# Moving GpSimd's array products to VectorE and ScalarE, with four changes of order in a fused mLSTM, attention and expert kernel

**Profile.** The page is one execution under the profiler, slowest core; times in us unless marked ns, Lnnn a source line. Parts: engine busy times, 40 slices in busy tenths (PEclk is TensorE's granted clock), DMA queues, the critical chain, the costliest instruction groups (busy, mean ns, idle before and its releaser), DMA issues.

```text
span 634.5 us, 12684 instructions
## 1 busy us (share of the span) xinstructions
PE 524.8 (83%) x3340; PEld 408.7 (64%) x3371; DVE 459.9 (72%) x1467; ACT 366.4 (58%) x924; POOL 280.8 (44%) x289
## 2 busy tenths in 40 slices
PE   5568999999988998998899999554589999999840
PEld 4444666767657666667567666343389999999840
DVE  7634668686778879879968877698776677776626
ACT  5165768577675686776665755543355555555520
POOL 7711025214242252752653726664765444444430
PEclk9568999999999999999999979665699999999985
DMA  6000000000000000000000502300332222222229
GB/s 168 34 2 0 1 0 1 2 1 0 1 2 0 1 2 6 30 1 14 22 1 14 150 5 43 128 30 22 79 92 74 64 60 65 64 60 66 67 76 323
DMA packets 34575, 28.08 MB, mean 44 GB/s; under 512 B 6824, under 2 KB 30266, under 8 KB 34529
## 3 DMA queue, kind: packets, MB, share of 16 engines
q1 hardware_dynamic: 24288, 16.45, 9.5%
q0 software_dynamic: 4352, 8.47, 3.7%
q10 hardware_dynamic: 5888, 2.62, 1.4%
HBM read 16.36 MB, written 11.67 MB: 44 GB/s over the span
## 4 chain that ended last, share of the span: by engine, by line
PE 44%; DVE 23%; issue 9%; ACT 8%; DMA 7%; POOL 4%; DVEq 2%; SPq 1%; another core or an unknown queue 1%; POOLq 0%; ACTq 0%
PE pO L1199 6%; PE pS L936 4%; PE pO L955 4%; PE pS L1186 3%; DVE x_tok L1487 3%; PE pA L1186 3%; PE pG L867 3%; ACT w L566 2%; PE pG L897 2%; PE pO L945 2%; DVE cacc L1323 2%; DMA expert_out<-yT,vext 2%; DMA ktok<-expert_out 2%; DVE PT L1382 2%; POOL expert_rows L1983 2%
## 5 line engine op out<-in xcount | busy, mean ns | idle before, releaser
L955 PEld LDWEIGHTS pO<-vext,PT 128*128 128x128 f32 x512 | 64.4, 194 | 23.3 <-DVE PT L1382 15.6
L955 PE MATMUL pO<-vext,PT 128*128 128x33 f32 x512 | 65.2, 272 | 6.0 <-DVE PT L1382 6.0
L936 PE MATMUL pS<-w,xact 128*128 128x512 f32 x128 | 66.9, 605 | 1.7
L790 ACT ACTIVATE sz<-pA,b1f 128x128 f32<-128x128 f32 x144 | 41.2, 368 | 40.7 <-PE pA L1186 40.7
L1975 POOL TENSOR_TENSOR var<-var,mhalf 128x16 f32<-128x16 f32 x16 | 49.1, 3073 | 28.9 <-DVE var L1414 28.9
L1975 POOL TENSOR_TENSOR rs<-rs,mhalf 128x4 f32<-128x4 f32 x16 | 16.4, 1024 | 102.5 <-DVE rs L1500 53.5
L1983 POOL DMA_INDIRECT expert_rows<-xrow,slot x48 | 49.2, 1026 | 25.0 <-issue 11.8
L790 ACT ACTIVATE sx<-pS,b1f 128x128 f32<-128x128 f32 x144 | 41.2, 367 | 32.5 <-PE pS L1186 31.7
L591 ACT ACTIVATE D<-pA 128x512 f32<-128x512 f32 x64 | 38.1, 595 | 34.3 <-remote 19.0
L2041 POOL DMA_INDIRECT expert_out<-yT,vext x36 | 35.4, 984 | 46.3 <-DVE yT L1812 45.4
L1382 DVE TENSOR_TENSOR PT<-pS,D 128x512 f32<-128x512 f32 x64 | 44.0, 687 | 9.7 <-ACT D L591 7.1
(11 more groups left out here) (348 smaller groups left out, 1381.8 us busy)
## 6 DMA issues: line engine op xcount, KB each, us to landing
vs<-expert_rows SPq DMA_DIRECT2D x36, 65.0 KB, 1.9
vext<-expert_rows SPq DMA_DIRECT2D x36, 65.0 KB, 1.8
x_tok<-in_x SPq DMA_DIRECT2D x8, 256.0 KB, 5.4
w<-in_L_ffn_W SPq DMA_DIRECT2D x8, 256.0 KB, 4.6
w<-in_L_ffn_W SPq DMA_DIRECT2D x1, 2048.0 KB, 10.3
xT<-expert_out SPq DMA_DIRECT2D x4, 512.0 KB, 5.3
out<-x_tok ACTq DMA_DIRECT2D x8, 256.0 KB, 6.6
expert_rows<-xrow,slot POOLq DMA_INDIRECT x48, 2.5
```

Source lines behind the costliest of these rows:

```text
L790: nc.scalar.activation(hidT[u % 2][:, k, :], bank[:, ROWS * (k % 2):ROWS * (k % 2 + 1)], ACT.Gelu, bias=b1f[:, u % WBUFS, k:k + 1]).then_i ...
L936: mm(pS[n % 2][:, :], xact2[t % 2][:, f, b, :], qbd2[t % 2][:, f, b].rearrange("p h i -> p (h i)"), start=True, stop=True).then_inc(sem("s ...
L955: last = mm(pO[b // 2][:, o:o + DE], PT[:, n % 2, h, :], vext2[t % 2][:, b, HPH * f + h, :], start=False, stop=True, skip_group_check=True)
```

**Old kernel.**

| what | value |
|---|---|
| median of three runs | 638.35 us (637.18 to 638.94) |
| profiled execution, its own time | 636.3 us |
| its span in the profile | 634.5 us |
| busy PE / DVE / ACT / POOL | 524.8 / 459.9 / 366.4 / 280.8 us |
| mean granted TensorE clock, 0-30 / 30-60 / 60-100 / 100-300 us | 0.76 / 0.73 / 0.96 / 1.00 |
| mean granted TensorE clock, 380-420 / 420-470 / 470-570 us | 0.80 / 0.61 / 1.00 |
| a pair of key projections (L878) at 204.87 us, step 3 | 0.24 us |

**Reference program.**

```python
x = x + mlstm(group_norm(x))          # causal over 1024 positions, 8 heads of 32
t = tokens(x)
t = t + causal_attend(layer_norm(t))  # softmax prefix mean, scores from one tanh layer
t = t + moe_ffn(layer_norm(t))        # 8 experts, top 2, hidden 512, gelu

def mlstm(x):                         # the parts that the change touches
    x_m, z = split(x @ W_up.T)
    x_act  = silu(causal_conv4(x_m))
    q, k   = blockdiag(Wq, x_act), blockdiag(Wk, x_act)
    v      = blockdiag(Wv, x_m)
    ig, fg = gates([q, k, v])
    Cmat   = (q @ k.T / sqrt(32)) * D(ig, cumsum(log_sigmoid(fg)))   # causal
    h      = head_norm(Cmat @ v / (max(|Cmat.sum|, exp(-m)) + eps))
    return ((h + skip * x_act) * silu(z)) @ W_down.T
```

**Change tried.** GpSimd made three array products in each step: the values scaled by the gates (`values_scaled`, 128 x 1056), the masked state (`masked_state`, 128 x 1056), and the skip term (`skipped`, two of 128 x 512). The first two go to VectorE, behind a step's first weighing and ahead of the gate columns; the skip term goes to ScalarE, ahead of the exponential of head 6. GpSimd keeps the small powers and the indirect transfers. With it come four changes of order or filling: in a step, the value product of head 2 stands ahead of the first projection of the next step, and the last projection ahead of the second transpose of heads and of head 5 (and the ring likewise); TensorE gets three matmuls of no use ahead of the first up-projections and four behind them; the routing output of the last step stands behind the first two expert tiles' inputs; the last scatter is spread over more of the first round.

```diff
@@ -82,8 +82,8 @@
     KV = ["k0", "v0", "k1", "v1", "k2", "v2", "k3", "v3"]
     STEP = [("score", -3), ("st0", 0), ("st1", 0), ("hnT", -2),
             ("st2", 0), ("st3", 0), ("k0", 1), ("v0", 1), ("count", -4), ("y0", -1),
-            ("k1", 1), ("v1", 1), ("k2", 1), ("v2", 1), ("y1", -1),
-            ("k3", 1), ("v3", 1), ("gateT", 1), ("q0", 1), ("q1", 1),
+            ("k1", 1), ("v1", 1), ("k2", 1), ("v2", 1), ("k3", 1), ("v3", 1), ("y1", -1),
+            ("gateT", 1), ("q0", 1), ("q1", 1),
             ("xm0", 3), ("down0", -1), ("down1", -1), ("tT", -3), ("xm1", 3), ("uq0", 1), ("uq1", 1), ("gtok", 1),
             ("z0", 0), ("z1", 0), ("fc", -2), ("logit", -3)]
 
@@ -510,6 +510,13 @@
                     act.wait_ge(sem("conv_done"), 2 * t + f + 1)
                     nc.scalar.activation(xact2[t % 2][:, f], cacc[:, f], ACT.Silu).then_inc(sem("xact_ready"), 1)
 
+            def skipped(t):
+                act.wait_ge(sem("xact_ready"), 2 * t + 2)
+                after(act, "y_ready", 2 * t)
+                for f in range(HALVES):
+                    nc.scalar.activation(sx[:, f], xact2[t % 2][:, f], ACT.Copy, scale=vecs[:, 2, f:f + 1]
+                                         ).then_inc(sem("sx_ready" if f else "waits_apart"), 1)
+
             def silu_z(t):
                 after(act, "y_ready", 2 * t)
                 for f in range(HALVES):
@@ -720,6 +727,7 @@
                     q_copy(t + 1)
                     q_diagonal(t + 1, 0)
                 if now:
+                    skipped(t)
                     exps(t, 6)
                 if t + 3 < T:
                     xm_copy(t + 3, 0)
@@ -1035,11 +1043,19 @@
                                       start=(f == 0), stop=(f == 1))
                     last.then_inc(written, 1)
 
+            def warm_up(bank, n):
+
+                for _ in range(n):
+                    mm(bank[:, :], wupT[:, 0, :], wupT[:, :, :].rearrange("p o c -> p (o c)"), start=True, stop=True)
+
+            taken(pe, None, "wup")
+            warm_up(pA[1], 3)
             pe.wait_ge(sem("xn_ready"), B)
             pe.wait_ge(sem("tables_made"), 1)
             pe.wait_ge(sem("pool_tables_made"), 1)
             up(0, 0, ("xm0", "xm1"))
             up(1, 0, ("xm0", "xm1"))
+            warm_up(pA[1], 4)
             for b in range(B):
                 qkv(0, b)
             gate_rows(0)
@@ -1073,9 +1089,10 @@
                 if nxt:
                     state(t, 2)
                     state(t, 3)
+                if now:
+                    values(t, 2)
+                if nxt:
                     qkv(t + 1, 0)
-                if now:
-                    values(t, 2)
                 if four:
                     counts(t - 4)
                 if one:
@@ -1087,12 +1104,13 @@
                     qkv(t + 1, 2)
                 if now:
                     values(t, 3)
+                if nxt:
+                    qkv(t + 1, 3)
                 if one:
                     turn_heads(t - 1, 1)
                 if now:
                     head(t, 5)
                 if nxt:
-                    qkv(t + 1, 3)
                     gate_rows(t + 1)
                 if now:
                     from_state(t, 1)
@@ -1392,6 +1410,23 @@
                                            bank[:, f * HPH * DE:(f + 1) * HPH * DE], ALU.mult, ALU.add
                                            ).then_inc(*((read, 1) if f else (sem("state_part"), 1)))
 
+            def masked_state(t):
+                taken(dve, t, "st3")
+                dve.wait_ge(sem("state_used"), 2 * t + 2)
+                v.tensor_tensor(KVm[:, :, :], KV[:, :, :],
+                                bc(headmask[:, :, :].rearrange("p h d -> p (h d)"), 1, HALVES * B),
+                                ALU.mult).then_inc(sem("state_ready"), 1)
+
+            def values_scaled(t):
+                dve.wait_ge(sem("gscale_ready"), t + 1)
+                taken(dve, t, "v3")
+                if t > 0:
+                    filled(dve, t - 1, "st3")
+                w = gtok2[t % 2][:, 0].rearrange("p b h -> p (b h)")
+                v.tensor_tensor(vs[:, :, :, :].rearrange("p b h d -> p (b h) d"),
+                                vext2[t % 2][:, :, :, :].rearrange("p b h d -> p (b h) d"), bc(w, 2, DE), ALU.mult
+                                ).then_inc(sem("vs_ready"), 1)
+
             def norm_a(t, f):
 
                 o = osb[:, f]
@@ -1596,6 +1631,8 @@
                 one, two, three, four = 0 <= t - 1 < T, 0 <= t - 2 < T, 0 <= t - 3 < T, 0 <= t - 4 < T
                 if now:
                     weigh(t, 0)
+                if nxt:
+                    values_scaled(t)
                 if t == 0:
                     conv(1, 0)
                     halo(2, 0)
@@ -1658,6 +1695,7 @@
                 if one:
                     residual(t - 1)
                 if nxt:
+                    masked_state(t)
                     gate_cols(t + 1)
                 if t + 2 < T:
                     conv(t + 2, 1)
@@ -1782,7 +1820,6 @@
             places(7)
             taken(dve, T - 1, "count")
             v.tensor_copy(tailrow[:, :], offs[0:1, :]).then_inc(sem("tails_known"), 1)
-            places_out(7)
 
             def inputs(r, u, e):
 
@@ -1847,6 +1884,7 @@
             dve.wait_ge(sem("b2_loaded"), 16)
             for u in range(2):
                 inputs(0, u, dve.value_load(packs0[0:1, 2 * ROUNDS + u:2 * ROUNDS + u + 1], min_val=0, max_val=E - 1))
+            places_out(7)
             round_(0, True)
             with dve.Fori(1, ROUNDS - 1) as r:
                 round_(r, True)
@@ -1946,40 +1984,16 @@
             select(weave[:, PACKS - 1:PACKS], [[0, 1]], ALU.not_equal, 1.0, 1 - MOE_TILES, 1
                    ).then_inc(sem("late_tables_made"), 1)
 
-            def values_scaled(t):
-                pool.wait_ge(sem("gscale_ready"), t + 1)
-                taken(pool, t, "v3")
-                if t > 0:
-                    filled(pool, t - 1, "st3")
-                w = gtok2[t % 2][:, 0].rearrange("p b h -> p (b h)")
-                g.tensor_tensor(vs[:, :, :, :].rearrange("p b h d -> p (b h) d"),
-                                vext2[t % 2][:, :, :, :].rearrange("p b h d -> p (b h) d"), bc(w, 2, DE), ALU.mult
-                                ).then_inc(sem("vs_ready"), 1)
-
-            def skipped(t):
-                pool.wait_ge(sem("xact_ready"), 2 * t + 2)
-                after(pool, "y_ready", 2 * t)
-                for f in range(HALVES):
-                    g.tensor_scalar(sx[:, f], xact2[t % 2][:, f], vecs[:, 2, f:f + 1], 0.0, ALU.mult, ALU.add
-                                    ).then_inc(sem("sx_ready" if f else "waits_apart"), 1)
-
-            def masked_state(t):
-                taken(pool, t, "st3")
-                pool.wait_ge(sem("state_used"), 2 * t + 2)
-                g.tensor_tensor(KVm[:, :, :], KV[:, :, :],
-                                bc(headmask[:, :, :].rearrange("p h d -> p (h d)"), 1, HALVES * B),
-                                ALU.mult).then_inc(sem("state_ready"), 1)
-
             def rsqrt(ap, n, ready, count, done):
                 pool.wait_ge(sem(ready), count)
                 g.tensor_tensor(ap, ap, mhalf[:, 0:n], ALU.pow).then_inc(sem(done), 1)
 
-            def scatter(s, choices):
+            def scatter(s, choices, batches=range(B)):
                 pool.wait_ge(sem("slots_ready"), s + 1)
                 pool.wait_ge(sem("row_part"), 2 * (s + 1))
                 pool.wait_ge(sem("rows_scaled_out"), B * (s + 1))
                 for k in choices:
-                    for b in range(B):
+                    for b in batches:
                         g.indirect_dma_start(
                             xs, bass.IndirectOffsetOnAxis(slots[side(s)][:, k, b:b + 1].bitcast(U32), 0),
                             xrows[side(s)][:, b, k, :], None
@@ -1996,8 +2010,6 @@
             def step(t):
                 now, nxt = t < T, t + 1 < T
                 one, three, four = 0 <= t - 1 < T, 0 <= t - 3 < T, 0 <= t - 4 < T
-                if nxt:
-                    values_scaled(t)
                 if one:
                     head_rstd(t - 1, 1)
                 if three:
@@ -2006,12 +2018,8 @@
                     scatter(t - 4, (0,))
                 if three:
                     row_scale(t - 3)
-                if nxt:
-                    masked_state(t)
                 if four:
                     scatter(t - 4, (1,))
-                if now:
-                    skipped(t)
                 if one:
                     rsqrt(rs1[:, :], B, "var1_ready", t, "rs1_ready")
                 if now:
@@ -2044,8 +2052,12 @@
                     ).then_inc(sem(f"y_sent{u}"), 16)
 
             for u in range(UNROLL):
-                if u % 2 == 0 and u < 4:
-                    scatter(7, (u // 2,))
+                if u == 0:
+                    scatter(7, (0,))
+                if u == 3:
+                    scatter(7, (1,), (0, 1))
```

(5 more changed lines are left out.)

**Estimate beforehand.** TensorE was taken to set the pace in the eight middle steps, some 44 us each. The terms -6 + 2 + 5 - 3 - 2.5 - 2 summed to -6.5 us, giving 632 us, between 623 and 642.

**After the run.** The edit cost 0.9% of the run time.

The changed kernel took 642.89 us (median of 12 runs, 641.38 to 647.33), the kernel before 637.76 us beside it (12 runs, 634.21 to 640.0). The ratio is 1.009, with a 95% interval of 1.0064 to 1.0116: slower by 0.9%. The profiled execution took 641.65 us, its span is 639.9 us.

A forecast was written before the change was run, and what follows sets the result against it.

The forecast's parts named there:

- The order of TensorE's work: TensorE, steps 0 to 6: value product earlier and last projection brought forward save about 6 of 10.1 us of waits.
- The skip products on ScalarE: ScalarE, path to the sixth head and the copy TensorE awaits: two products, 0.60 us each; 5 of 9.6 us charged.
- The two products on VectorE: VectorE, before score copy and gate columns: two products, 1.3 us each, placed where it idles; 2 us charged over seven steps.
- The warming matmuls: First projections, at 0.48 us a pair on the lower clock instead of 0.24: warm-up should return 3 us.
- The last routing output later: Kernel's end: routing output from 454.17 holds the first expert tile until 457.91; placing it later should return 2.5 us.
- The last scatter spread: Kernel's end: spreading the last scatter should return 2 us.
- The rival that I named: Steps: ScalarE's 9.6 us and VectorE's 7 x 2.6 us land mostly on the path, 644 us; slower given 0.20.

**Why the prediction was wrong.**

The forecast was 632 us, between 623 and 642, and faster; the kernel took 642.89 us, 0.9% slower than before. **The main cause is the placing of two things in the steps, and not the work that was moved.** With the skip products two instructions later on ScalarE and with TensorE's old order, all else as changed, the kernel took 634.4 us, 0.38% faster than before (ratio 0.9962, 0.9938 to 0.9987). In the traces, the stretch from the first product from the state in step 0 to that in step 7 took 300.7 us before, 309.4 after, and 300.9 with the two undone.

- **The order of TensorE's work, forecast as -6 us: this step failed.** I counted two waits, 5.6 us for VectorE's state update and 4.5 us for ScalarE's gate copy, and took 6 of their 10.1 us as gained; a new wait I put at nothing. Both waits did go. But the ring has two banks, and in its new order the second transpose of heads takes the bank of the last key projection, which ScalarE empties, in steps 4 to 6, only behind 1.71 us of router rows, the output copy and the squares. The new wait is 7.7 us in all, 0.7 us in each of steps 1 to 3 and 1.8 to 1.9 in each of steps 4 to 6, and it stands ahead of head 5 and the gate rows. With the old order put back alone the median was 639.9 us, 3.0 us less, with intervals that overlap, and the trace of the steps was 5.5 us shorter. Put back on top of the later skip products it was worth 6.3 us (640.66 to 634.4), and 6.5 in the traces. A term of -6 was about +6 there: 12 us of error, more than the whole miss of 10.9 us.
- **The skip products on ScalarE, forecast as +5 us: the place was right, and the size near.** Their 1.33 us ahead of head 6's exponential delay the copy of the next up-projection, and the down-projection waits as long: 5.3 us in four steps. With the products moved behind that copy, where ScalarE had idled 1.90 us, the second halves of steps 1 to 4 took 84.7 us instead of 88.7 (84.5 before the change). The median fell by 2.2 us with the new order in place, which is not clear of the noise, and by 5.5 us (639.9 to 634.4) with the old one; in the traces the steps got 2.0 and 3.0 us shorter.
- **The two products on VectorE, forecast as +2 us: no cost was found.** With them back on GpSimd alone the kernel took 644.19 us, which is the same within the noise, and the first halves of steps 0 to 3 lasted 85.0 us instead of 81.2. What I had not counted is that GpSimd's masked state holds VectorE up while it runs, as the section on the hardware shows; how much of the 3.8 us comes from that was not followed.
- **The warming matmuls, forecast as -3 us: wrong.** The first three queue behind transposes that wait until 29.12 us, and then take 5.4 us on the chain that ended last; the first head came 2.6 us later. The projections that they were to speed up fell back to 0.48 us a pair (granted clock 0.50) after an idle 1.92 us. The 2.6 us are partly chance: with the same instructions ahead of it, the first head came at 59.7 us in the trace with the later skip products, where the granted clock rose earlier (0.84 from 32 to 36 us, 0.55 after). The first product from the state is steadier: at 66.5 to 67.2 us in the five traces with warming matmuls, and at 64.4 and 64.7 in the two changed kernels without. Left out on top of the two undone placings, they brought the first expert tile 2.0 us forward (0.5 of it ahead of them), and the median from 634.4 to 633.33 us, within the noise.
- **The last routing output later, forecast as -2.5 us: borne out.** From the list of tiles to the first tile it took 9.3 us before (449.40 to 458.69) and 7.1 after (457.20 to 464.31). No run undid this alone. Another 2.0 us of the drain were gained ahead of the list, where GpSimd's skip products (1.35 us) no longer stood ahead of its powers (1.04 us, and 5.75 for two); that they are the reason is argued from the traces only, and the forecast had no term for it.
- **The last scatter spread, forecast as -2 us: nothing to be seen.** From the first tile to the end it took 175.8 us before and 175.5 after, and 174.8 to 178.3 in the seven traces of changed kernels.

The rival that I named, ScalarE's and VectorE's added work on the path with 644 us, came near the time but for half the wrong reason: VectorE's part showed no cost, and the order of TensorE's work, which I had booked as the largest gain, stood in its place. Undone one at a time, the two placings took 2.2 and 3.0 us off the median, and together 8 us. In the traces of the steps they nearly add, 2.0 and 5.5 us alone and 8.5 together; but with the old order alone the rest of the kernel was 3.4 us longer than after, 1.3 us of it in the drain, where the granted clock was 0.59 ahead of the down-projection. What stays open is why the expert tiles took 2.0 us more in that trace.

**What to carry to other kernels.**

Before an instruction that takes a bank of a small ring is moved, write down whose bank it takes now, which engine empties that bank, and what stands ahead of that on that engine; the wait that the move removes says nothing of the one that it makes. Work that goes to another engine is priced by the instruction behind it: look some instructions further for an idle time as long as the work. Filler matmuls start where the queue lets them; behind an instruction that waits, they run when the real work could. Putting them ahead of what waits was not tried here.

**What the runs showed of the hardware.**

GpSimd's masked state held VectorE up. Before, VectorE's scan of 32 x 128 lay beside GpSimd's masked state of step 1, which then took 2.42 us. First VectorE, then GpSimd, both before; then VectorE after, where GpSimd does nothing and VectorE makes the same product:

```profile
123.81 2.48 DVE L1340 TENSOR_TENSOR_SCAN lc<-fmin,lcar,fabs 32x128 f32<-32x128 f32 x1 [0.27 <-ACT fabs L550]
```

```profile
123.59 2.42 POOL L1969 TENSOR_TENSOR KVm<-KV,headmask 128x1056 f32<-128x1056 f32 x1 [14.72 <-PE pO L945]
```

```profile
126.70 0.47 DVE L1358 TENSOR_TENSOR_SCAN lc<-fmin,lcar,fabs 32x128 f32<-32x128 f32 x1
...
134.99 1.25 DVE L1416 TENSOR_TENSOR KVm<-KV,headmask 128x1056 f32<-128x1056 f32 x1
```

The scan took 2.48 us and ended 0.28 us behind GpSimd's product; alone it took 0.47 us. The eight scans of each kernel, before and after (shortest, median and longest in ns):

```profile
L1340 DVE TENSOR_TENSOR_SCAN lc<-fmin,lcar,fabs x8: 471/1481/2475, 53.6 to 348.2; 32x128 f32<-32x128 f32 x8
```

```profile
L1358 DVE TENSOR_TENSOR_SCAN lc<-fmin,lcar,fabs x8: 472/472/473, 56.3 to 355.5; 32x128 f32<-32x128 f32 x8
```

Before, the four that lay beside the masked state took 2.47 to 2.48 us, the other four 0.47 to 0.49. The profile shows the delay as a longer busy instruction, not as idle time. The two together lasted from 123.59 to 126.29 us, 2.70 us; on VectorE alone they are 0.47 + 1.25 = 1.72 us. Its busy time in all fell from 459.9 to 449.4 us though it did more; the four scans alone got 8.0 us shorter. The Trainium skill, page "SBUF — State Buffer", section "SBUF: two separate sides", says that a VectorE instruction with two SBUF inputs and a GpSimd instruction that reads SBUF share one pair of ports, that the one that starts first has it for the whole instruction, and that the other is blocked. These rows agree with it: GpSimd's product started 0.22 us ahead of the scan.

The masked state took 2.42 us on GpSimd and 1.25 on VectorE. The Trainium skill, page "GPSIMD Engine Reference", section "4.1 Engine selection", puts two-input elementwise work on GpSimd at about twice VectorE's time, which this agrees with (1.9 times).
